# Quantisation of x in the stage that forms s, as jobs of 2048 columns, and w_down's beside the last steps and the merged matrices

**Profile.** One profiled execution on the slowest core, in us unless ns is written; L12 is line 12 of the kernel. 1 busy time (PEld: TensorE's weight loads), 2 busy tenths in 40 slices (PEclk: granted clock), 3 DMA queues, 4 the chain that ended last, 5 costly groups with the idle time before them and its releaser, 6 DMA issues.

```text
span 3274.5 us, 49708 instructions; the slowest of 8 cores (3254.1 to 3274.5 us)
## 1 busy us (share of the span) xinstructions
PE 2758.9 (84%) x15566; PEld 1235.7 (38%) x15566; DVE 2077.5 (63%) x3157; ACT 1858.4 (57%) x2468; POOL 299.9 (9%) x512
## 2 busy tenths in 40 slices
PE   2356655678677999999999998899999999999996
PEld 1233333333333444444444444333333333333332
DVE  7899999966555677887877778443342326434233
ACT  5677777765444234444444444346676773567794
POOL 0000011110001000000000000121111112111100
PEclk9977777789678999999999999899999999999998
DMA  7433345443775112222122122645455436645564
GB/s 227 145 111 119 113 164 171 150 138 118 244 241 184 67 52 75 64 69 75 55 78 75 55 75 76 235 126 142 133 127 156 119 95 194 189 135 132 140 179 145
DMA packets 321764, 424.87 MB, mean 130 GB/s; under 512 B 215132, under 2 KB 225372, under 8 KB 319334
## 3 DMA queue, kind: packets, MB, share of 16 engines
q1 hardware_dynamic: 278310, 276.43, 29.8%
q0 software_dynamic: 43200, 145.26, 12.6%
HBM read 276.39 MB, written 145.23 MB: 129 GB/s over the span
## 4 chain that ended last, share of the span: by engine, by line
PE 61%; issue 16%; DVE 10%; ACT 6%; DMA 5%; DVEq 0%; SPq 0%; ACTq 0%; POOL 0%; POOLq 0%
PE ps_o L1795 9%; PE ps_u L1397 8%; PE ps_o L1404 8%; PE ps_s L1419 7%; PE ps_u L1616 6%; PE ps_u L1631 6%; PE ps_s L1777 5%; DVE mem L436 3%; PE ps_s L1246 3%; PE ps_u L1873 3%; PE ps_s L534 2%; DMA s_tm<-mem 2%; DVE mem L434 1%; PE ps_u L1002 1%; DMA mem<-x_in 1%
## 5 line engine op out<-in xcount | busy, mean ns | idle before, releaser
L1807 ACT ACTIVATE mem<-ps_s,front_small 128x1024 bf16<-128x1024 f32 (+3 forms) x640 | 591.7, 991 | 283.9 <-PE ps_s L1777 282.0
L534 PE MATMUL ps_s<-identb_sb,mem 128*128 128x128 bf16 x2016 | 185.1, 250 | 236.5 <-ACT mem L564 103.7
L1397 PE MATMUL ps_u<-mem 128*128 128x512 bf16 (+1 forms) x1536 | 339.2, 364 | 4.5 <-DMA mem<-xqT 4.5
L1419 PE MATMUL ps_s<-mem 128*128 128x512 bf16 x1408 | 340.2, 384 | 0.0
L1404 PE MATMUL ps_o<-mem 128*128 128x512 bf16 (+1 forms) x1536 | 336.0, 362 | 0.0
L1493 ACT ACTIVATE mem<-ps_u 128x512 f32<-128x512 f32 x192 | 107.8, 562 | 382.0 <-PE ps_u L1397 240.2
L534 PEld LDWEIGHTS ps_s<-identb_sb,mem 128*128 128x128 bf16 x2016 | 154.1, 113 | 288.1 <-issue 267.8
L1531 DVE TENSOR_TENSOR mem<-mem,ps_o 128x512 f32<-128x512 f32 x192 | 123.2, 642 | 209.8 <-PE ps_o L1404 117.0
L1795 PE MATMUL ps_o<-mem 128*64 128x512 bf16 (+3 forms) x1280 | 239.6, 370 | 14.9 <-DVE mem L1837 6.9
L1616 PE MATMUL ps_u<-mem 128*128 128x512 bf16 x1024 | 242.5, 384 | 11.2 <-DVE mem L1643 11.2
L1631 PE MATMUL ps_u<-mem 128*128 128x512 bf16 x1024 | 232.7, 380 | 9.1 <-ACT mem L1677 8.5
(11 more groups left out here) (184 smaller groups left out, 3996.7 us busy)
## 6 DMA issues: line engine op xcount, KB each, us to landing
mem<-x_in SPq DMA_DIRECT2D x64, 512.0 KB, 4.0
mem<-x_in SPq DMA_DIRECT2D x16, 1024.0 KB, 7.9
s_tm<-mem POOLq DMA_DIRECT2D x32, 512.0 KB, 4.6
mem<-s_tm SPq DMA_DIRECT2D x32, 512.0 KB, 5.6
x<-mem POOLq DMA_DIRECT2D x32, 512.0 KB, 7.3
g<-mem POOLq DMA_DIRECT2D x32, 512.0 KB, 4.0
mem<-x SPq DMA_DIRECT2D x32, 512.0 KB, 5.9
mem<-g SPq DMA_DIRECT2D x32, 512.0 KB, 7.2
```

Of the source, the lines that this page charges most:

```text
L534: mm = e.transpose(ps[:, 128 * b:128 * b + 128], x[:, 128 * b:128 * b + 128], identb)
L1397: mm = e.matmul(grp(pb[n % 2][:, 0:nw], 128), xT[:, 128 * ec:128 * ec + 128], gu_cols(w_g, ec, si), start=(ec == 0), stop=(ec == EC - 1))
L1419: mm = e.matmul(grp(pb[4 + half], 128), f_hT[d % 2][:, 128 * ic:128 * ic + 128], w_d.rearrange("p (c i r) -> p c i r", i=IC, r=128)[:, 4 * ...
L1807: e.activation(grp(PT[t % 3], 512)[:, :, 0:w], grp(ps_s[t % 2], 512)[:, :, 0:w], AF.Exp, bias=b_sh[:, 8 * C + p:8 * C + p + 1], scale=0.12 ...
```

**Starting point.**

| | before |
|---|---|
| time, median of 2 runs | 3278.07 us (3275.34 to 3280.81) |
| profiled execution, its own time | 3276.05 us |
| its span on the slowest core (core 5) | 3274.5 us |
| busy over the span | TensorE 84%, VectorE 63%, ScalarE 57% |
| first merged-matrix groups of the chain of waits | 722 us |
| first evacuation of the stage that forms s (normalised tile) | 797 us |
| load of x's quantised tiles by the FFN stage, in the chain | 1049 us |
| first FFN matmul in the chain | 1054 us |

**Reference program.**

```python
xn = _layernorm(x, axis=-1)
# s: attention over the 64 channels of a head (the scores are summed over the sequence),
#    so scores, softmax, w_v and w_o merge into one 1024 x 1024 matrix per batch element
scores = einsum('bnsh,bnsk->bnhk', mp_norm(q), mp_norm(k) / sqrt(S))
s = (xn * 0.5 + (softmax(scores) @ v) @ w_o_n * 0.5) / sqrt(0.5)
# ffn with blockwise 4-bit quantisation, 16 columns a block, of x and of the weights
def fp4_quant_dequant(x):
    scale = max(|x| over the block) / 6
    return nearest_of_GRID(x / scale) * scale
h = silu(fq(xn) @ fq(w_gate).T) * (fq(xn) @ fq(w_up).T)
x = x + s * silu(fq(h) @ fq(w_down).T)
```

**Modification.** x is quantised in the stage that forms s: there x is loaded again anyway, ScalarE normalises it in f32 in place, and VectorE quantises a pair of tiles as one job of 2,048 columns, with the two additions of the pair between its first three operations. The quantised tiles of a pair are transposed and stored during the next pair. The steps write xn's transposed tiles (bf16, made there for q and k) to a new DRAM array `xnT`, and the stage that forms s loads them for its matmul in place of transposing again; s's sum goes to a buffer of its own. In the steps, chunks 0, 1 and half of 2 of w_down stand on VectorE in steps 14 to 16, which had no weights; the others are quantised beside the merged matrices, which use two banks of PSUM in place of four, the other two being w_down's transposes. The last pair of x is finished while the FFN stage begins. A cut of the diff:

```diff
 
     xqT_d = scratch("xqT", T, D, BF16)
+    xnT_d = scratch("xnT", T, D, BF16)
     s_tm = scratch("s_tm", T, D, F32)
...
         if s == 0:
             if n >= 2:
-                e.wait_ge(q_o, n - 1)
+                e.wait_ge(q_o, n if QX[0] <= n <= Q_H else n - 1)
         elif s == 4:
             e.wait_ge(q_w, n + 1)
         else:
...
 
 
-    SIDE_AT = {k: 8 + k for k in range(-1, 14)}
...
+    SIDE_AT = {k: 8 + k for k in range(-1, NP + 1)}
+    QS = [2 * i for i in range(30)]
+    QX = [60 + p for p in range(NP)]
+    Q_H = 60 + NP
 
...
         for src, dst, x, o, qd, k in SIDES[i]:
             if k >= 44:
-                e.wait_ge(q_o, SIDE_OF[max(43, k - 2)][4])
+                e.wait_ge(q_o, SIDE_OF[{44: 41, 45: 43}.get(k, k - 2)][4])
+                if k == 44:
+                    e.wait_ge(ln_sum, NT)
+                if k == 45:
+                    e.wait_ge(w4_st[0], slot(42))
             elif k >= 4:
                 e.wait_ge(q_o, SIDE_OF[k - 4][4])
...
         e.wait_ge(q_o, SIDE_OF[44 + c][4])
         for g in range(3):
             n = 3 * c + g
-            if n >= 2:
-                e.wait_ge(d_ev, n - 1)
+            e.wait_ge(*((p0_ev, 4 * NT - 1 + n) if n < 2 else (d_ev, n - 1)))
             blocks_pe(e, pb_dt[n % 2], wd_o[c % 2][:, D * g:I_FFN], min(EC, IC - EC * g)).then_inc(d_tr, 1)
 
...
     def x_sp(e, p):
         if p >= 3:
-            e.wait_ge(q_o, QX[p - 3] + 2)
+            e.wait_ge(ln_bf, 2 * (p - 2))
         e.dma_start(out=grp(p0_x2[p % 3], D),
...
 
     def ln_xn_act(e, p):
         e.wait_ge(ln_rs, p + 1)
+        if p >= 2:
+            e.wait_ge(tr_ps, TRN["x", 2 * p - 3] + 1)
         for h in range(2):
             t, xv = 2 * p + h, p0_x2[p % 3][:, D * h:D * h + D]
-            e.activation(xv, xv, AF.Identity, bias=ln_nb[:, t:t + 1],
...
+            e.activation(p0_xnb[p % 2][:, D * h:D * h + D], xv, AF.Identity,
+                         bias=ln_nb[:, t:t + 1], scale=ln_r[:, t:t + 1]).then_inc(ln_bf, 1)
 
...
         side_sp(e, 8)
         for k in STEPS0:
             cv_sp(e, k + 1)
+            if k == NP - 4:
+                x_sp(e, NP - 1)
             if k + 2 in SIDE_AT:
                 side_sp(e, SIDE_AT[k + 2])
-            if 0 <= k and k + 3 < NP:
+            if 0 <= k < NP - 4:
                 x_sp(e, k + 3)
-        side_sp(e, 22)
         for z in range(2):
-            e.wait_ge(xq_st[z], 256)
             e.wait_ge(cv_st[z], 16 * 20)
...
-            elif k < NP:
-                x_quant_dve(e, k, 0, 4)
+            side_dve(e, SIDE_AT[k], 0, 9)
             if 0 <= k and k + 1 < NP:
                 ln_rs_dve(e, k + 1)
             q_hat_dve(e, j)
             qk_sum_dve(e, j + 1)
-            if 0 <= k < NP:
-                x_quant_dve(e, k, 0 if k in SIDE_AT else 4, 9)
             if k == NP:
                 sm_mul_dve(e, 0)
+            else:
+                side_dve(e, SIDE_AT[k], 9, 18)
             q_hat_dve(e, j + 1)
             if k == 10:
                 sm_max_dve(e, 0)
...
             if 0 <= j + 3 < NT:
                 tr_act(e, "x", j + 3)
-            if k >= 1:
-                tr_act(e, "xq", j)
-                tr_act(e, "xq", j + 1)
             if k == 9:
...
                 ln_sum_act(e, k + 2)
             if k + 1 < NP:
                 ln_xn_act(e, k + 1)
-            if k in SIDE_AT:
...
         for k in STEPS0:
-            if k >= 1:
-                for t in (2 * k - 2, 2 * k - 1):
-                    e.wait_ge(tr_ev, TRN["xq", t] + 1)
-                    e.dma_start(out=xqT_d[128 * t:128 * t + 128, :],
-                                in_=xqT_sb[t % 2]).then_inc(xq_st[t % 2], 16)
+            xt_pool(e, 2 * k + 1)
             cv_pool(e, k, 0, 2)
-            if k in SIDE_AT:
+            if SIDE_AT[k] < 22:
                 side_pool(e, SIDE_AT[k])
+            xt_pool(e, 2 * k + 2)
             cv_pool(e, k, 2, 4)
+
+    def xt_pool(e, t):
+        if t < 0 or t >= NT:
+            return
+        e.wait_ge(tr_ev, TRN["x", t] + 1)
+        e.dma_start(out=xnT_d[128 * t:128 * t + 128, :],
+                    in_=p0_xT[t % 4]).then_inc(xt_st[t % 4], 16)
 
 
...
         if n % 32 == 0:
             e.wait_ge(at_set, 2 * bl + 2)
-        if n < 4:
+        if n < 2:
             e.wait_ge(p0_ev, 4 * NT - 3 + n)
         else:
...
+
+
+    D_AFTER = {15: (0, 1), 23: (2,), 31: (3,), 47: (4,), 55: (5,)}
 
     def sm_dve(e):
+        side_dve(e, 24, 9, 18)
         sm_max_dve(e, 1)
+        side_dve(e, 25, 0, 9)
         sm_sum_dve(e, 1)
         sm_mul_dve(e, 1)
+        side_dve(e, 25, 9, 18)
+        for i in range(26, 30):
+            side_dve(e, i)
 
     def m_all_pe(e):
-        for n in range(16, 64):
-            m_pe(e, n)
+        for n in range(15, 64):
+            if n >= 16:
+                m_pe(e, n)
+            for c in D_AFTER.get(n, ()):
+                d_tr_pe(e, c)
 
     def sm_m_act(e):
         sm_ev_act(e, 1)
-        for n in range(16, 20):
...
+        for n in range(15, 64):
+            if n >= 16:
+                m_act(e, n)
+            for c in D_AFTER.get(n, ()):
+                d_tr_act(e, c)
+            if n == 19:
+                cv_out_act(e, NP, 0, 4)
+                sm_exp_act(e, 1)
 
...
 
-    def a_load_sp(e, j):
-        if j >= 4:
-            e.wait_ge(a_st[j % 4], slot4(j - 4))
-        e.dma_start(out=a_x[j % 4], in_=x_in[128 * j:128 * j + 128, :]).then_inc(a_xin[j % 4], 16)
+    def a_x_sp(e, p):
+        if p >= 2:
+            e.wait_ge(q_o, QX[p - 2] + 1)
+        for j in (2 * p, 2 * p + 1):
+            e.dma_start(out=a_x[j % 4], in_=x_in[128 * j:128 * j + 128, :]).then_inc(a_xin[j % 4], 16)
+
+    def a_xT_sp(e, p):
+        if p == 1:
+            e.wait_ge(at_set, 4)
+        if p >= 2:
+            e.wait_ge(a_ps, 2 * p - 2)
+        for j in (2 * p, 2 * p + 1):
+            e.dma_start(out=a_xT[j % 4],
+                        in_=xnT_d[128 * j:128 * j + 128, :]).then_inc(a_tin[j % 4], 16)
 
     def a_sp(e):
+        side_sp(e, 25)
         e.wait_ge(p0_scd, NT)
         e.wait_ge(cv_w, 56)
-        for j in range(4):
...
+        for z in range(4):
+            e.wait_ge(xt_st[z], 128)
+        a_x_sp(e, 0)
+        a_xT_sp(e, 0)
+        side_sp(e, 26)
+        a_x_sp(e, 1)
+        a_xT_sp(e, 1)
+        for i in range(27, 30):
+            side_sp(e, i)
+        for p in range(NP):
+            if p >= 2:
+                a_xT_sp(e, p)
+                a_x_sp(e, p)
+            if p < 8:
+                i, q = p // 4, p % 4
                 if q == 0:
                     for z in range(2):
                         e.wait_ge(w4_st[z], slot((20, 42)[i] + z))
...
-        return [0, 1] if j == 0 else [c for c, j0 in D_FIRST.items() if j0 + D_LAG == j]
...
+    def a_sum_pe(e, j):
+        e.wait_ge(a_tin[j % 4], slot4(j))
+        if j >= 2:
+            e.wait_ge(a_s, j - 1)
+        for half in range(2):
+            for i in range(EC):
+                mm = e.matmul(ps_s[j % 2][:, 512 * half:512 * half + 512],
+                              a_xT[j % 4][:, 128 * i:128 * i + 128],
+                              m_T[j // NT_B][i][:, 512 * half:512 * half + 512],
+                              start=(i == 0), stop=(i == EC - 1))
+        mm.then_inc(a_ps, 1)
 
     def a_tr_pe(e, j):
-        e.wait_ge(a_xbd, j + 1)
+        e.wait_ge(q_o, QX[j // 2] + 1)
         if j >= 2:
-            e.wait_ge(a_xTd, j - 1)
-        for ec in range(EC):
-            mm = e.transpose(pb_at[j % 2][:, 128 * ec:128 * ec + 128],
-                             a_xb[j % 2][:, 128 * ec:128 * ec + 128], identb)
-        mm.then_inc(a_tr, 1)
+            e.wait_ge(a_tev, j - 1)
+        blocks_pe(e, pb_at[j % 2], a_xq[j % 2], EC).then_inc(a_tr, 1)
 
     def a_pe(e):
+        d_tr_pe(e, 6)
         e.wait_ge(m_ev, 64)
-        a_tr_pe(e, 0)
...
+        for p in range(NP):
+            a_sum_pe(e, 2 * p)
+            a_sum_pe(e, 2 * p + 1)
+            if p == 0:
+                d_tr_pe(e, 7)
+            else:
+                a_tr_pe(e, 2 * p - 2)
+                a_tr_pe(e, 2 * p - 1)
+
+    def a_xn_act(e, j):
+        e.wait_ge(a_xin[j % 4], slot4(j))
+        e.activation(a_x[j % 4], a_x[j % 4], AF.Identity, bias=ln_nb[:, j:j + 1],
+                     scale=ln_r[:, j:j + 1]).then_inc(a_xn, 1)
+
+    def a_tr_act(e, j):
         e.wait_ge(a_tr, j + 1)
         if j >= 2:
-            e.wait_ge(a_ps, j - 1)
...
+            e.wait_ge(xq_st[j % 2], slot(j - 2))
+        e.activation(xqT_sb[j % 2], pb_at[j % 2], AF.Copy).then_inc(a_tev, 1)
 
     def a_act(e):
-        e.wait_ge(ln_sc, 2)
...
+        a_xn_act(e, 0)
+        a_xn_act(e, 1)
+        d_tr_act(e, 6)
+        a_xn_act(e, 2)
+        a_xn_act(e, 3)
+        d_tr_act(e, 7)
+        for p in range(1, NP):
+            a_tr_act(e, 2 * p - 2)
+            a_tr_act(e, 2 * p - 1)
+            if p + 1 < NP:
+                a_xn_act(e, 2 * p + 2)
+                a_xn_act(e, 2 * p + 3)
+
```

(106 more changed lines are left out.)

132 lines of the change are left out of this document (33 added, 99 removed).

**Forecast.** VectorE was taken to set the pace in the q and k steps and, after the change, in the s stage; -134 - 8 + 40 + 7 + 10 + 5 = -80 us gave 3198 us, range 3150 to 3243.

**Effect.** The edit saved 1.2% of the run time.

| | before | after |
|---|---|---|
| time, median | 3280.65 us (10 runs) | 3245.03 us (11 runs) |
| ratio, with its 95% interval | 1 | 0.9884 [0.9861, 0.9908] |
| profiled execution, span of the slowest core | 3274.5 us (core 5) | 3240.5 us (core 7) |
| first sum of squares of q and k (tile 0) | 175.5 | 170.1 |
| last one (tile 31) | 709.8 | 618.1 |

The change is faster by 1.2%, 36 us at the medians, and not the 80 us of the forecast. One of the 10 and three of the 11 executions fell in a slower state, with cores at a lower granted clock; the ratio leaves them out, and without them the medians are 3280.5 and 3243.0 us. The lower part of the table (us from the start of the span) is read from VectorE's instructions in order of time on the slowest core of each.

The account below looks back on a forecast made before the run.

Parts of the forecast that it names:

- VectorE sets the pace of the steps.: Stage forming q and k: VectorE, busy 96.2 of 100 us, was said to limit steps repeating every 36.6 us.
- A step of 27 us: Steps 0 to 13 forming q and k: each falls from 36.6 to 27 us, 14 x 9.6 = 134 us gained.
- waiting for each other's halves: Steps 0 to 13: VectorE (about 22 us) and ScalarE (23) wait for each other, one reason the step was put at 27.
- the forecast's 142 us of the steps: Steps forming q and k: 134 us gained in steps 0 to 13 and about 8 more in steps 14 and 15.
- 40 us are lost at the boundary.: Between last step and first job of x: w_down's chunks and softmax take VectorE 114 us, where TensorE's matrices took 74.
- The s stage takes about as long as before.: Stage forming s: VectorE sets the pace at 17 us a pair, 260 us to its last addition against 253.
- 10 for transfers: Stage forming s: moving 4.4 MB a pair at 260 GB/s while weights load may cost 10 us more.
- 5 for the last job: End of the s stage: the last job reaches into the next stage, costing 5 us.
- The strongest way to be slower: S-stage pairs stretched to 24 us (+112), steps of 32 giving 65 back, 40 lost: about 3365 us; slower by over 2% 0.05.

**Why the prediction was wrong: the direction held, but the steps gained 92 us and not 142, and 59 were given back.**

**What the change did, and the main cause.** The measured 1.2% (median 3280.65 to 3245.03 us) come from the steps that form q and k, which end 92 us earlier on the slowest core. Two things left them together, VectorE's jobs of x and the transposes and evacuations of their results on TensorE and ScalarE, and both were needed: in the kernel before with the jobs cut to a few columns the steps ended only 26 us earlier and the time fell by 0.9% [0.6, 1.2]; with the transposes and evacuations left out alone, nothing moved (0.9992 [0.9978, 1.0005]); with both out, the steps ended 95 to 109 us earlier and the time fell by 2.9% (0.9709 [0.9678, 0.9740]), 95 us. The kernel after has to do the jobs elsewhere and gives 49 us back between the steps and the first addition of the s stage, and 10 us in that stage (45 and 23 on average over the cores).

**"VectorE sets the pace of the steps."** It was busy 96 of 100 us, and that was right but only half. Beside its 36.6 us lay a second limit: with VectorE's jobs of x cut to a few columns the steps still took 32 to 38 us. In the trace of that kernel ScalarE stands 6.2 us for the transposes of x's quantised tiles, which TensorE does only behind 32 matmuls, and VectorE then waits some 8 us for ScalarE's square root. The Trainium skill, in "Perfetto Trace Analysis", Identifying the Most-Contended Engine, calls the engine with the highest occupancy the one to optimise first; here taking 8.8 us of a step from that engine gave 2.0. The forecast took the removal of x's evacuations into ScalarE's sum of work only. Once VectorE's jobs were out, taking the transposes and evacuations out as well gave 4.7 us more a step (34.9 to 30.2), against some 2 us of work that they are on each of the two engines: their place in the order counted, and with them left in, the steps became only 2.0 us shorter.

**"A step of 27 us", the term that failed.** The forecast took 9.6 us off each of steps 0 to 13, and 8 us more off steps 14 and 15. A step was 29.2 us on average over steps 1 to 13 on the slowest core, and the wait that the forecast had missed there is ScalarE's for x: in steps 8 to 12, 31.7 us on that core, the load of x stood behind loads of layer 1's (L1) weights and of w_up whose buffers were not yet free. With that load issued first these steps took 26.1 to 27.9 us and steps 1 to 13 27.4 us on average, close to the 27 of the forecast, and VectorE's first job of x came 12 us earlier on average, 23 on the slowest core.

That the other steps came out near 27 us was in part luck. The forecast had taken VectorE's own work as 36.6 - 14.7 = 22 us; two tiles quantised in turns take 13.3 us (509.82 to 523.08 us in the trace of the kernel before), since the durations of instructions behind one another overlap by about 0.1 us and must not be added up. What it called waiting for each other's halves was not looked for in the orders. In steps 1 to 7 and 13 the trace shows a ring, at 26.5 us, or 28.9 in the four steps that also transpose w_o: VectorE's weights job, TensorE's transposes, ScalarE's evacuations, those of q and k, VectorE's sum of squares. With the same kernel, 3.4 us less of ScalarE's work a step left steps 1 to 7 where they were; 2.9 us less of VectorE's gave 0.6 to 2.6; the square root moved ahead of the evacuations gave 0.1 to 0.6, and VectorE's wait moved from the root to the evacuations of q and k. That this ring sets the step fits all three, but no run opens it.

In numbers, the forecast's 142 us of the steps came to 92: the first sum of squares came 5.4 us earlier (a full 9.6 had been counted for that step); steps 1 to 13 gave 480.3 - 379.7 = 101 us and not 125; and steps 14 and 15, for which 8 us less had been put down, took 7.9 us more (55.7 against 47.8), and the half step behind them 6.5 us more (12.7 against 6.2). Steps 14 and 15 had held no weights before and were 23 to 25 us long; the forecast had taken them for full steps without looking at them.

**"40 us are lost at the boundary."** It was 49. The work was cheaper than forecast (a chunk of w_down takes some 18 us and not 20), but VectorE stood still for 39 us: 27.0 for the load of chunk 3, issued only after a wait for the last stores of the L1 weights, and 12.0 for TensorE's transposes of chunk 0, which stand behind the first 16 groups of the merged matrices. With the load of chunk 3 issued ahead of that wait, VectorE's idle time for w_down fell from 27.0 to 4.9 us and the stretch from the last sum of squares to the first job of x by 15 us on average over the cores, 18.6 on the slowest. The 12 us were seen in the trace only; no run takes them away.

**"The s stage takes about as long as before."** VectorE sets the pace there, with 16.3 us a pair where 17 had been put down. On the slowest cores the stage took 10 us more than before and not the 22 forecast (7, 10 for transfers and 5 for the last job); on average over the cores it took 23 us more (258.8 against 236.1), so the small number owes something to luck, in how slow core 5 was there before. The waits for transfers that were feared did not come: over the fullest stretch, 800 to 850 us, the core moved 283 GB/s and VectorE was still busy 47.8 of 50 us.

```profile
800.00:850.00 50.00, 31.97 (x146) 14.63 (x144) 47.81 (x35) 14.71 (x14) 6.83 (x13) 0.77 0.80 283
```

The Trainium skill, in "Perfetto Trace Analysis", Optimization Strategy, says that a kernel with several regimes may gain by interleaving them. The trace agrees in part: the moved work went where VectorE had waited 126.5 us before the additions of the s stage in the kernel before (800 to 1060 us), and 33 us are what the whole change left.

```profile
DVE mem L1287 <- PE ps_s L1246: 126.5, 23, 28.3
```

**The range.** The median of 3245.0 lies 2 us above the upper end of the range, 3243, and the gain of 36 us is less than half of the 80. The errors, on the slowest cores, were 50 us too much for the steps and 9 too little for the boundary, against 12 us too much caution in the s stage. The strongest way to be slower, pairs stretched to 24 us by transfers, did not occur; of its other half, steps of 32 us, steps 8 to 12 came near with 31.7.

**What to carry to other kernels.**

An engine at 96% can hide a second limit right beside it, as here, so before a relief is priced, look through the orders of the other engines for the items that stand next to the work that goes: which engine will wait for which, once the busy one no longer covers it. When work is moved to another stage, the loads that feed it and the waits ahead of them in the queue's program have to be moved as well; here two such orders, one of x's load and one of w_down's, cost about 12 and 15 us. Steps that are not like the others (the last two) are costed by their own rows.

**What the runs showed of the hardware.**

One job of 2,048 columns took hardly longer than two of 1,024 in turns, though each of its nine instructions waits for the one before: 16.3 us a pair with two additions of 1.22 us in it, so 13.9 us, against 13.3 us. The gaps are short, and two of its pauses are filled by the additions:

```profile
765.60 2.29 DVE L420 TENSOR_REDUCE mem<-mem 128x128 f32<-128x2048 f32 x1
767.80 1.21 DVE L1268 SCALAR_TENSOR_TENSOR mem<-mem,ps_s 128x1024 f32<-128x1024 f32 x1
768.93 0.22 DVE L423 TENSOR_SCALAR mem<-mem 128x128 f32<-128x128 f32 x1
769.06 1.22 DVE L1268 SCALAR_TENSOR_TENSOR mem<-mem,ps_s 128x1024 f32<-128x1024 f32 x1
...
781.89 2.29 DVE L420 TENSOR_REDUCE mem<-mem 128x128 f32<-128x2048 f32 x1
```

And the cores differ where a step waits for a transfer: steps 8 to 12 took 27.7 to 29.9 us on core 0 and 30.7 to 34.1 on core 7, with the same program; with the load of x issued early the cores lay within 1 us.
